# A two-layer perceiver kernel: fewer maxima and late value chunks in the first step, a third pair of score banks, and unread matmuls in TensorE's waits

## The edit

- The list of slots is rebuilt: two slots instead of three follow the first scores of a layer, and a group's shift has one maximum of the next group ahead of it instead of two.
- The last two chunks of `v` (11 with four tiles, 12 with one) are projected after the first scores, and ScalarE copies them after the first exponentials. The first slot waits for no copy of `v`.
- In a layer's last group, scores go round three pairs of banks (the third is 4 and 5). The layer-1 weights that bank 5 held for a moment go to bank 7.
- The maximum is kept with its own sign and subtracted, which takes one small VectorE operation out of each shift.
- `keep_busy(n)` issues n matmuls of 256 columns into bank 0 that nothing reads. They stand among layer 1's first maxima (where value chunks are also placed anew), and in the waits of layer 1 behind its cross attention. Layer 0 has none.

```diff
+def slot_list():
+    out = [("shift", 0, 0)]
+    for g in range(1, NG):
+        out.append(("max", g, 0))
+        if g > 1:
+            out.append(("shift", g - 1, 0))
+        out += [("max", g, k) for k in range(1, NB)]
+    return out + [("shift", NG - 1, 0)]
...
-        front, back = (0, 3) if n == 0 else (1, 1)
+        front, back = (0, 2) if n == 0 else (1, 1)
...
+def score_bank(B):
+    g, i = B // NB % NG, B % NB
+    first = B - i
+    return (2 * (first % 2), 2 - 2 * (first % 2), 4)[i % 3] if g + 1 == NG else 2 * (B % 2)
...
+LAST_V = 2
 def v_bank(l, c):
-    return 2 + c % 2 if l == 0 else c % 4
+    if l == 0 or c >= NB - LAST_V:
+        return 2 + c % 2
+    return c if c < 4 else 1 + (c - 1) % 3
...
             def shift(reads):
-                link(V.tensor_reduce(mneg[:, :], mx[:, :, :], AX, ALU.max))
-                link(V.tensor_scalar(mneg[:, :], mneg[:, :], -1.0, None, ALU.mult))
+                link(V.tensor_reduce(mtop[:, :], mx[:, :, :], AX, ALU.max))
...
+            def keep_busy(n):
+                for _ in range(n):
+                    one(ps[:, 0, 0:2 * P], ident, view["sel"][:, 0:1].to_broadcast([P, 2 * P]))
...
             def scores(G, i):
-                if B % (NG * NB) >= 2:
-                    pe.wait_ge(exp_done, B - 1)
+                if G % NG == 0 and i == 1:
+                    pe.wait_ge(v_set, (G // NG + 1) * NB)
+                if G % NG == 0 and i == 0:
+                    pe.wait_ge(v_set, G // NG * NB + NB - LAST_V)
+                elif G % NG == NG - 1 and i == 2:
+                    pe.wait_ge(max_read, (G // NG + 1) * READS_OF_LAYER)
+                elif score_user(B) is not None:
+                    pe.wait_ge(exp_done, score_user(B) + 1)
...
                     for G, i in here:
                         scores(G, i)
+                    if n == 0:
+                        for v in range(NB - LAST_V, NB):
+                            v_chunk(l, v, wv)
                     for s in back:
                         max_slot(l, s)
...
-            pe.wait_ge(v_set, NB)
             pe.wait_ge(v_ones, 1)
-            cross(0)
+            cross(0, view["wv0"])
...
             v_chunk(1, 3, view["wv1"])
+            v_chunk(1, 4, view["wv1"])
             pe.wait_ge(ev("q1_n"), 1)
             one(ps[:, 6, GQ:2 * GQ], spread[:, :], q_d).then_inc(ev("q1_rows"), 1)
-            v_chunk(1, 4, view["wv1"])
             v_chunk(1, 5, view["wv1"])
+            v_chunk(1, 6, view["wv1"])
+            keep_busy(2)
             pe.wait_ge(q_ready, 2)
             for c in range(NB):
                 max_pair(1, c)
-                for v in range(6 + (NB - 8) * c // NB, 6 + (NB - 8) * (c + 1) // NB if c + 1 < NB else NB):
-                    v_chunk(1, v, view["wv1"])
-            pe.wait_ge(v_set, 2 * NB)
-            cross(1)
+                if c in (3, 7, 11, 12):
+                    v_chunk(1, 7 + (3, 7, 11, 12).index(c), view["wv1"])
+                else:
+                    keep_busy(1)
+            cross(1, view["wv1"])
+            keep_busy(2)
             cross_out(view["wp1"], "x1")
+            keep_busy(4)
             yT_of("ln4")
...
             causal_mask()
+            keep_busy(2)
             pe.wait_ge(ev("sa1_rope"), 1)
...
             last.then_inc(ev("sa1_qkT"), 1)
+            keep_busy(2)
...
             last.then_inc(ev("sa1_scores"), 1)
-            turn_probs("sa1", "sa1_exp")
+            keep_busy(4)
+            turn_probs("sa1", "sa1_exp", busy=1)
...
             last.then_inc(ev("sa1_av"), 1)
+            keep_busy(1)
...
             one(ps[0:T, 6, 128:256], attT[:, :], view["wproj1"]).then_inc(ev("sa1_proj"), 1)
+            keep_busy(3)
             yT_of("ln5")
             one(ps[0:T, 6, 0:E1], yT[:, :], view["gate1"]).then_inc(ev("ffn1_logits"), 1)
+            keep_busy(2)
```

More of the change, by code:

```diff
@@ L55, in pair_bank @@
     return 4 + 2 * (k % 2)
[L58 to L70, removed]
+def slot_list():
[6 more added lines that the diff above has]
+    return out + [("shift", NG - 1, 0)]
+SLOTS = slot_list()
+EARLY_SLOTS = 2
 def slots_of_steps():
-    out, at = [], len(EARLY_SLOTS)
+    out, at = [], EARLY_SLOTS
     for n in range(NG * len(STEPS_OF_GROUP)):
-        front, back = (0, 3) if n == 0 else (1, 1)
+        front, back = (0, 2) if n == 0 else (1, 1)
         out.append(([s for s in range(at, at + front) if s < len(SLOTS)],
@@ L107, in reads_before, with score_user @@
     return l * READS_OF_LAYER + NB + uses(SLOTS[:s])
+def score_bank(B):
+    g, i = B // NB % NG, B % NB
+    first = B - i
+    return (2 * (first % 2), 2 - 2 * (first % 2), 4)[i % 3] if g + 1 == NG else 2 * (B % 2)
+def score_user(B):
+    return max((b for b in range(B - B % (NG * NB), B) if score_bank(b) == score_bank(B)), default=None)
 STEPS = 2 * (NB + 1)
@@ L114, in v_schedule, with v_user @@
 def v_schedule(c):
-    done = [0, 0, 1, 1, 2, 2] + [2 + min(6, -(-2 * n // 3)) + max(0, 3 * (n - 8) // 4) for n in range(NB)] + [NB]
+    done = [0, 0, 1, 1, 2, 2] + [2 + min(6, -(-2 * n // 3)) + max(0, 3 * (n - 8) // 4) for n in range(NB)] + [NB - LAST_V]
     at = c + KEYS_AHEAD
-    return range(done[at - 1] if at else 0, done[at] if c + 1 < NB else NB)
+    return range(done[at - 1] if at else 0, done[at] if c + 1 < NB else NB - LAST_V)
+LAST_V = 2
 def v_bank(l, c):
-    return 2 + c % 2 if l == 0 else c % 4
+    if l == 0 or c >= NB - LAST_V:
+        return 2 + c % 2
+    return c if c < 4 else 1 + (c - 1) % 3
+def v_user(l, c):
+    return max((b for b in range(c) if v_bank(l, b) == v_bank(l, c)), default=None)
 def width(c):
@@ L176, in perceiver @@
         mx = sb("mx", [P, 2, NB])
-        mneg = sb("mneg", [P, 2])
+        mtop = sb("mtop", [P, 2])
         mhl = sb("mhl", [P, 2, GC])
@@ L387, in exps @@
                         act.wait_ge(scores_done, B + 1)
-                        b0, w = 2 * (B % 2), tiles(i) * P
+                        b0, w = score_bank(B), tiles(i) * P
                         nc.scalar.activation(prob[:, B % PROBS, :].rearrange("p (u c) -> p u c", u=2)[:, :, 0:w],
                                              ps[:, b0:b0 + 2, 0:w], ACT.Exp, scale=XSCALE).then_inc(exp_done, 1)
+                        if g == 0 and i == 0:
+                            for v in range(NB - LAST_V, NB):
+                                v_out(l, v)
             def norm_std(tag):
@@ L436, in _ @@
             nc.scalar.activation(q_n[:, T:2 * T], q_n[:, T:2 * T], ACT.Exp, scale=-0.5).then_inc(ev("q1_std"), 1)
-            for c in range(1, NB):
+            for c in range(1, NB - LAST_V):
                 v_out(1, c)
@@ L494, in max_slot @@
                     r, c = slice(p * HALF, p * HALF + GC), slice(p * P, (p + 1) * P)
-                    V.tensor_tensor(qst[r, g, c], ps[r, bank(s), 0:P], qst[r, g, c].bitcast(F32),
-                                    ALU.add).then_inc(shift_ready, 1)
+                    V.tensor_tensor(qst[r, g, c], qst[r, g, c].bitcast(F32), ps[r, bank(s), 0:P],
+                                    ALU.subtract).then_inc(shift_ready, 1)
                 dve.wait_ge(shift_ready, 2 * (NG * l + g + 1))
@@ L500, in shift @@
                 dve.wait_ge(max_read, reads)
-                link(V.tensor_reduce(mneg[:, :], mx[:, :, :], AX, ALU.max))
-                link(V.tensor_scalar(mneg[:, :], mneg[:, :], -1.0, None, ALU.mult))
+                link(V.tensor_reduce(mtop[:, :], mx[:, :, :], AX, ALU.max))
                 hi, lo = (mhl[:, :, r] for r in SHIFT_ROWS)
-                link(V.tensor_copy(hi.bitcast(F32R), mneg[:, :]))
-                V.tensor_tensor(lo.bitcast(F32R), mneg[:, :], hi, ALU.subtract).then_inc(shift_cols, 1)
+                link(V.tensor_copy(hi.bitcast(F32R), mtop[:, :]))
+                V.tensor_tensor(lo.bitcast(F32R), mtop[:, :], hi, ALU.subtract).then_inc(shift_cols, 1)
             def copy_acc(G):
@@ L534, in cross @@
                 shift(reads_before(l, 0))
-                for s in range(len(EARLY_SLOTS)):
+                for s in range(EARLY_SLOTS):
                     max_slot(l, s)
@@ L543, in cross @@
                     if l == 0 and g == NG - 1 and j == 1:
-                        dve.wait_ge(ev("l1_wkps"), 1)
+                        dve.wait_ge(ev("l1_ps"), 1)
                         V.tensor_copy(wk1c[:, :], ps[:, 7, 0:D])
@@ L550, in cross @@
                         V.tensor_copy(qgb1[QROWS:P, :], ps[QROWS:P, 7, D + 2:D + 4]).then_inc(ev("l1_wk"), 1)
-                        dve.wait_ge(ev("l1_wqps"), 1)
-                        V.tensor_copy(wq1c[:, :], ps[:, 5, 0:D]).then_inc(ev("l1_weights"), 1)
+                        V.tensor_copy(wq1c[:, :], ps[:, 7, D + 4:2 * D + 4]).then_inc(ev("l1_weights"), 1)
                 copy_acc(G0 + NG - 1)
@@ L804, in v_chunk @@
             def v_chunk(l, c, w):
-                ring = 2 if l == 0 else 4
-                if c >= ring:
-                    pe.wait_ge(v_set, l * NB + c + 1 - ring)
```

(15 more changed lines are left out.)

## The computation

```
# per layer l; every sublayer is residual on x and reads LN(x)
q = LN(x) @ Wq + bq          # 16 heads of 8
k = ctx @ Wk + bk            # ctx: 6272 x 128;  layer 1: q and k are normalised per head, with gamma and beta
v = ctx @ Wv + bv
x = x + softmax(q k^T / sqrt(8)) v @ Wo + bo
x = x + causal_self_attention(LN(x)) @ proj      # layer 0: 16 heads of 64; layer 1: 16 of 8 with rotary positions
x = x + moe(LN(x))                               # layer 0: 8 experts, top 2; layer 1: 32 experts, top 1; each with a shared expert
```

## The kernel as it stood

| what | us |
|---|---|
| time, median of 3 runs | 344.98 (343.69 to 345.43) |
| the profiled execution's own time | 346.77 |
| span of that execution | 345.0 |
| TensorE (PE) busy | 289.9 (84%) |
| VectorE (DVE) busy | 225.3 (65%) |
| ScalarE (ACT) busy | 167.7 (49%) |
| TensorE pieces of the chain that ended last, between 292.49 and 311.8 us, all at a granted clock of 0.50: 3.55, 0.42, 2.58, 1.93, 1.90, 0.38, 0.70, 0.38, 0.44 | 12.28 |

### Profiler output for the unedited kernel

How to read it: one execution, slowest core, us unless ns; L and a number is a source line. 1 busy time by engine, 2 the same in 40 slices (tenths; PEclk the granted TensorE clock), 3 DMA queues, 4 the chain that set the end, 5 groups by cost and what they waited for, 6 DMA issues and landing times.

```text
span 345.0 us, 8208 instructions
## 1 busy us (share of the span) xinstructions
PE 289.9 (84%) x3518; PEld 202.8 (59%) x3518; DVE 225.3 (65%) x474; ACT 167.7 (49%) x225; POOL 30.3 (9%) x24
## 2 busy tenths in 40 slices
PE   4899869999999989987695876999999795658976
PEld 1445637777777845462284554777777673144645
DVE  5679776999991015567977788799897003527562
ACT  2354414757576866869923223575756682011000
POOL 6520000000000012241510000000000000000000
PEclk9999965999999999999989696799999999555999
DMA  7567953656400810110339998473789200000000
GB/s 268 216 141 156 186 152 91 127 123 131 97 2 4 335 59 1 48 47 0 70 68 177 228 373 358 101 154 97 149 280 429 89 5 0 0 2 1 0 2 6
DMA packets 8116, 41.16 MB, mean 119 GB/s; under 512 B 2192, under 2 KB 2512, under 8 KB 7568
## 3 DMA queue, kind: packets, MB, share of 16 engines
q1 hardware_dynamic: 7936, 40.32, 43.1%
q10 hardware_dynamic: 144, 0.31, 0.3%
HBM read 21.32 MB, written 0.03 MB: 62 GB/s over the span
## 4 chain that ended last, share of the span: by engine, by line
PE 62%; DVE 23%; ACT 8%; issue 3%; DMA 2%; POOL 0%; SPq 0%; DVEq 0%; ACTq 0%
PE ps L775 60%; DVE mx L489 6%; ACT prob L389 3%; DVE mx L483 3%; DVE arena L520 2%; DVE arena L517 2%; DVE qst L477 1%; DMA kst<-arena 1%; DMA consts<-in_const 1%; ACT arena L369 1%; DVE arena L526 1%; PE ps L921 1%; ACT arena L371 1%; DVE avsb L511 1%; PE ps L787 0%
## 5 line engine op out<-in xcount | busy, mean ns | idle before, releaser
L389 ACT ACTIVATE prob<-ps 128x1024 f32<-128x1024 f32 (+1 forms) x104 | 100.1, 975 | 60.2 <-PE ps L775 59.3
L489 DVE TENSOR_REDUCE mx<-ps 128x1 f32<-128x512 f32 (+1 forms) x156 | 95.5, 655 | 14.8 <-PE ps L775 11.7
L775 PE MATMUL ps<-kst,qst 64*128 64x512 f32 (+1 forms) x208 | 54.1, 519 | 13.8 <-DVE mx L489 7.0
L775 PEld LDWEIGHTS ps<-qst,kst 64*128 64x128 f32 x784 | 56.9, 200 | 9.6 <-ACT prob L389 2.8
L775 PE MATMUL ps<-qst,kst 64*128 64x128 f32 x784 | 60.6, 285 | 1.7 <-DVE qst L495 0.5
L775 PE MATMUL ps<-prob,vaug 128*18 128x128 f32 x1568 | 60.1, 283 | 1.9 <-issue 1.9
L775 PEld LDWEIGHTS ps<-prob,vaug 128*18 128x18 f32 x1568 | 42.6, 100 | 13.2 <-issue 9.3
L775 PEld LDWEIGHTS ps<-kst,qst 64*128 64x128 f32 x208 | 21.4, 202 | 34.9 <-issue 16.0
L483 DVE TENSOR_REDUCE mx<-ps 128x2 f32<-128x1024 f32 (+1 forms) x26 | 29.1, 1158 | 3.5 <-PE ps L775 3.3
L354 ACT ACTIVATE vaug<-ps 128x512 f32<-128x512 f32 (+1 forms) x26 | 14.4, 571 | 28.6 <-PE ps L775 28.6
L511 DVE COPY avsb<-ps 128x256 f32<-128x256 f32 x8 | 3.4, 420 | 34.8 <-PE ps L775 34.8
(11 more groups left out here) (205 smaller groups left out, 271.0 us busy)
## 6 DMA issues: line engine op xcount, KB each, us to landing
kst<-arena SPq DMA_DIRECT2D x48, 192.0 KB, 3.5
kst<-arena SPq DMA_DIRECT2D x48, 128.0 KB, 2.6
arena<-in_experts SPq DMA_DIRECT2D x1, 5760.0 KB, 18.3
kst<-arena SPq DMA_DIRECT2D x24, 144.0 KB, 3.1
w<-in_experts SPq DMA_DIRECT2D x1, 3456.0 KB, 13.0
w<-in_late SPq DMA_DIRECT2D x1, 3284.5 KB, 11.2
arena<-in_experts SPq DMA_DIRECT2D x1, 3072.0 KB, 10.4
arena<-in_ctxT SPq DMA_DIRECT2D x2, 768.0 KB, 7.6
```

Of the source, the lines that this page charges most:

```text
L389: nc.scalar.activation(prob[:, B % PROBS, :].rearrange("p (u c) -> p u c", u=2)[:, :, 0:w], ps[:, b0:b0 + 2, 0:w], ACT.Exp, scale=XSCALE). ...
L489: V.reduce_max(mx[:, p, k:k + 1], ps[:, bank(s, p), 0:width(k)], AX).then_inc(max_read, 1)
L775: return mm(out_, lhsT, rhs, start=start, stop=stop, skip_group_check=True)
```

## Expected

TensorE bounds the cross attention steps, at a clock not always granted. Order of work 7 us plus clock gains in the cross attentions and tail would be 25 us, 320 us; one gain may be partial, so 323 us, range 315 to 334.

## Timing with the edit

Faster: a run takes 4.8% less time than it did.

The changed kernel takes 328.23 us (median of 10 runs, 327.02 to 335.25) beside 346.33 us for the kernel before (10 runs, 343.69 to 351.76): a ratio of 0.9522, 95% interval 0.9475 to 0.9569. The profiled execution took 332.5 us, span 330.7, at a mean granted clock of 0.959; six of the ten runs have 0.974 or 0.979 and the others 0.949 to 0.969, so this first profile shows more of the lower clock than most runs have. A second profile of the same kernel, of a run of 326.82 us at 0.984, stands with the experiments.

The account below looks back on a forecast made before the run.

Parts of the forecast that it names:

- idle for near half the time: Cross attention steps and 292 to 318 us: the clock runs at 0.50 after a few microseconds with TensorE idle nearly half the time.
- The order of the work: Both layers' cross attention: earlier shift matmuls, one slot less, a smaller shift and a third bank pair save 7 us in sum.
- The first shift no longer behind the copies of `v`: First shift of each layer: its matmuls start about 1.1 us earlier in layer 1, as much or a little more in layer 0.
- One maximum less in a layer's first step: First step, paced by VectorE: one slot less saves 1.3 us per layer; moved value chunks fit into TensorE's idle time.
- The third pair of score banks and the smaller shift: Shifts and last group: perhaps 1 us per layer, since TensorE is already about 95% busy in the last group.
- The clock behind the first steps: Some 10 us behind each layer's first step at 0.50 shrink by about 3.8 us at 1.00; 7 us for two layers.
- With the gap filled I expect the clock to stay: Cross attentions: once the gap is filled the clock stays at 1.00, saving 7 us for two layers.
- Layer 1's first maxima: Layer 1's cross attention: a clock gain of 1 to 2 us on top of the 7 us for two layers.
- The tail: At full clock, 6 us saved on TensorE's chain and 4.5 us on 134 instructions; overruns cost 1 to 2 us.
- The piece of 3.55 us on the chain: Tail: one piece of TensorE's 12.3 us on the chain at 0.50, which would halve, 6 us saved over the 12.3 us.
- The experts' first half: Tail: 134 instructions that took 17.89 us would take 13.4 us at full clock, 4.5 us saved.
- Overruns: Tail: 21 unread matmuls, about 0.5 us each, mostly shorter than their waits; where they overshoot they cost 1 to 2 us.

## Afterwards

### Why the prediction was right, and where its terms were off

The forecast was 323 us, with 315 to 334 us as the range; 328.2 us came. Its mechanism held in the main: TensorE's clock falls in stretches where it waits, and matmuls that nothing reads mostly keep it up.

**The main cause.** With the change complete but for its unread matmuls the kernel took 340.2 us, with them 328.2 us and in six later runs 329.2 us; the kernel before took 346.3 us. So about 12 of the 18 us are the unread matmuls. The split is rough: without them three runs took 340.2 to 340.4 us at a mean granted clock of 0.904, and a fourth took 332.4 us at 0.943. But the gains of the reordered work, read stage by stage below, add up to 6.5 us, or 8.2 us with a stop of 1.67 us that has gone (below), which leaves 10 to 12 of the 18 us for the unread matmuls. In the traces the stretch behind layer 1's cross attention takes 58.3 us before, 58.6 us without them (30.7 us of it at the lower clock), and 52.3 or 53.2 us with them (3.4 us at the lower clock). The stretch between the two layers' last copies of the accumulator takes 162.7 us before, 159.8 us without them and 155.7 or 154.1 us with them. Put alone into the kernel before, in that last stretch only, they gave 341.6 us and a stretch of 54.9 us. That stretch took 52.3 to 54.9 us in all six profiles with them and 58.3 and 58.6 us in the two without.

The granted clock shows only its two levels, 0.50 and 1.00, in these traces. The Trainium skill, "TensorE: Matmul & The Clock Gate", Part 1, says the same: two states, chosen by how busy the engine has been lately. The traces agree on the two levels. How busy TensorE was in the five microseconds ahead of a fall differs widely: 1.34 us ahead of the fall at 291.8 us before the change, 2.51 us ahead of that at 209.9 us in layer 1, 3.88 us ahead of that at 46.0 us in layer 0, and 3.34 us ahead of that at 48.2 us after the change. The prediction had the clock fall where TensorE was "idle for near half the time". In layer 0 that reading was wrong: before the change the window from 45 to 50 us, with 2.31 us busy, lies for the most part behind the fall.

**The order of the work: forecast 7 us, measured 6 us.** 346.3 us fell to 340.2 us without the unread matmuls, with about as much time at the lower clock in the two profiles (61 and 65 us). The six figures measured below, three for each layer, add up to 6.5 us. The stop of 1.67 us in layer 1's last group that has gone adds to that, and 1.1 us that layer 1's first maxima took longer go off; this makes 7.1 us, beside 6.7 us between the two spans (345.0 and 338.3 us). The parts were sized less well than the sum:

- The first shift no longer behind the copies of `v`: forecast 1.1 us in layer 1 and a little more in layer 0, measured 1.04 us (from the last reduction to the shift's matmuls 1.68 us before, 0.64 us after) and 1.66 us in layer 0. The dropped VectorE operation is about 0.2 us of each.
- One maximum less in a layer's first step: forecast 1.3 us per layer, measured 0.92 us in layer 0 and 0.63 us in layer 1, from the shift's matmuls to the first maximum of the next step (6.58 to 5.66 us, and 6.30 to 5.67 us). What was off is the step that the moved value chunks "fit into TensorE's idle time" at no cost. They fit, but they stand ahead of the next maximum in TensorE's order, and VectorE, which sets the pace there, waits 1.06 us for that maximum's matmuls.
- The third pair of score banks and the smaller shift: forecast 1 us per layer because TensorE was "already about 95% busy". Measured about 1.1 us per layer for the banks alone (15.38 to 14.33 us and 14.33 to 13.14 us between the last two copies). So this term came out by luck, with a wrong reason: a busy share of 95% left room for a sixth more work in the same time. The busy share hid it: the same sixteen score matmuls are recorded as 1.44 us before and 1.11 us after. The chain of before said it plainly: 1.03 us of ScalarE and 1.27 us of TensorE took turns, 2.36 us for two blocks, with two pairs of banks between them. With three, two blocks took 2.03 us, which is two exponentials of ScalarE end to end.

**The clock behind the first steps: forecast 7 us for the two layers, got in some runs only.** The first profile after the change (332.5 us) still has 13.6 us at the lower clock in layer 0 up to its last copy and 6.8 us behind layer 1's first step. A second profile of the same program (326.8 us) has none behind either, and layer 0 ends 5.0 us earlier. TensorE was equally busy just before the place of the fall, for 3.34 and 3.33 of 5 us. Taken together, in the four profiles that have the new first steps and no extra matmuls in them, the stretch at the lower clock lasted 13.6, 0, 6.8 and 10.2 us behind layer 0's first step and 6.8, 0, 6.8 and 0 us behind layer 1's; in the two profiles with the old first steps it was 13.7 and 10.2 us both times. "With the gap filled I expect the clock to stay" failed as a certainty. Filling the waits that are left did not pay either: with more unread matmuls in them the clock fell there in neither of two profiles, but it fell in other places (in one at 119, 290 and 313 us), and on one chip both kernels had the same time, 329.4 and 329.2 us. The Trainium skill, "TensorE: Matmul & The Clock Gate", Part 1, says that the monitor's window runs freely, without regard to the kernel's start; that would let equal waits end differently from run to run. No run here shows the monitor itself.

**Layer 1's first maxima: forecast 1 to 2 us, measured 2.0 us.** From the first maximum's reduction to the shift's reduction VectorE took 16.4 us before and 14.4 us after. Without the unread matmuls it took 17.6 us, so the new places of the value chunks alone gained nothing here.

**The tail: forecast 10.5 us before overruns and 8.5 to 9.5 us net, measured 6.0 and 5.1 us.** Three things were mis-sized:

- The piece of 3.55 us on the chain was to be halved. It was two things in one, the query and key projections (1.1 us of it on the path) and a causal mask that TensorE does while VectorE already turns the result. From the start of that piece to the scores 4.94 us became 4.06 us, 0.9 us saved and not 1.8. Over the whole self attention (286.71 to 312.79 us before, 278.38 to 300.43 us after) 4.0 us came, not 6.
- The experts' first half, 17.9 us to the end of its matmuls, was to take 13.4 us and took 15.2 us, small matmuls and VectorE's first masks ahead of it included.
- The end of the kernel took 0.75 us longer than before (15.0 us instead of 14.2 us from the experts' first activation). Between the experts' halves TensorE waits 1.6 us for VectorE, with no unread matmuls there, and the clock fell at 317.9 us, after five microseconds with 3.36 us busy. In the kernel before TensorE was as busy at that place (3.35 us from 328 to 333 us) and kept 1.00. This is not the chance of one run: all six profiles with unread matmuls in the tail have such a stretch of 3.4 us, which begins 2.2 to 4.2 us after the experts' first activation, and need 15.0 to 15.9 us from that activation to the end; the two profiles without them have no such stretch and need 14.2 us. Why was not tried.

Overruns were small: in the first profile the unread matmuls end 0.1 to 0.4 us after the result that TensorE was waiting for at four of the nine places.

**What stays open.** Why the clock falls or stays after equal waits, and why it falls between the experts' halves just where the unread matmuls stand ahead. And 1.7 us in layer 1's last group: the kernel before had an idle TensorE for 1.67 us there (from 269.83 to 271.50 us), the changed one did not, and nothing was tried on it.

### What to carry to other kernels

Where a trace has long stretches at the lower granted clock behind short waits, put matmuls that nothing reads into the waits, no longer than the wait at full clock, and count the gain from the pieces that are really on the path; here 32 of them, at 0.5 to 0.6 us each, gave about 12 of 340 us. Expect a probability and not a guarantee, and compare several runs with their clocks before you believe one profile. Do not read a busy share near 100% as a full engine: look whether two engines take turns on the chain with the buffers between them full. One more buffer can then pay, until one of the two works without a wait; here it paid 1.1 us a layer.

### What the runs showed of the hardware

The same program, with the same work and the same waits, had mean granted clocks from 0.949 to 0.984 and times from 326.8 to 335.3 us; the kernel without unread matmuls went from 0.904 and 340.2 us to 0.943 and 332.4 us in one run of four. A run's clock explained nearly all of its spread: the changed kernel's runs with the same mean granted clock lay within 1.4 us of each other.

In the kernel before, and in the kernel before with the tail's unread matmuls, TensorE stopped for the same time at the same instruction of layer 1's last group, with nothing in the profile to wait for. Of the latter:

```profile
270.27 0.40 PE L775 MATMUL ps<-prob,vaug 128*18 128x128 f32 x4
272.35 0.84 PE L775 MATMUL ps<-prob,vaug 128*18 128x128 f32 x16 [1.67 <-issue]
```

None of the six profiles with the changed order has it; the longest such gap in that group there is 0.46 us. The last large packets of the experts' weights had moved 0.8 to 0.9 us before the stop in both cases, and one packet of the instruction queue (0.02 MB) 0.5 to 0.7 us before it. Such packets stand in the other profiles too, without a stop behind them. What the cause is was not tried.
